# Second attention: the blocks of a transposed quad that stay in their band copied by Pool

## The chip, the cores and the metric

One core of one Trainium2 chip. The metric is the device time of one execution in microseconds (us); the time of a kernel is the median of its runs.

## The reference

Two transformer layers in float32 on x of shape (2, 1024, 128): a causal attention with 16 heads of 8, a linear layer in frequency space, a second attention without a mask, and a mixture of experts, each after a layer norm and added to x. The change lies in the second attention alone: 16 heads of 64 over 1024 tokens, for each of the two batches.

```python
q = hidden_states @ Wq
k, v = jnp.split(hidden_states @ Wkv, 2, axis=-1)
scores = jnp.einsum('bid,bjd->bij', q, k) * scale
probs = jax.nn.softmax(scores, axis=2)
out = jnp.einsum('bij,bjd->bid', probs, v)
return _batch_to_heads(out, heads) @ Wo + bo
```

## The kernel before

The second attention (`full_attention`) works through 16 steps, one for each pass of two heads (8) and batch (2). A step has 16 units: 2 halves of the queries (blocks) x 2 heads x 4 tiles of 128 queries. A unit is one tile of 128 queries against all 1024 keys of one head. The four tiles of one head and half are a quad, so a step has four quads (units 0 to 3, 4 to 7, 8 to 11, 12 to 15) and a block is two of them.

For each unit u, five things are done, each by another engine, and each engine runs its own list in a fixed order:

- TensorE makes the scores (128 x 1024) by two half products each of a high and a low part of the keys (lines 876, 877), into one of three score slots; it is two units ahead of VectorE.
- VectorE takes the negated row maximum (line 950), one unit ahead.
- ScalarE makes the exponentials and their row sums into `probs` (line 1049).
- VectorE transposes `probs` in 32 x 32 pieces into `turned` (line 960). Such a transpose leaves each piece in its own band of 32 partitions, so the large transpose needs the pieces moved between bands.
- When the quad's four units are transposed, 16 blocks of 32 partitions x 1024 numbers (128 KB each) go from `turned` to `probsT`: block (a, c) goes from band a to band c of the partitions. SyncE issues the eight DMAs with a = 0 and 1 (`place_quad`, line 829), Pool the eight with a = 2 and 3 (`place_part_of_quad`, line 1094). `turned` has two buffers (TURNED) and `probsT` three (RING).

The values matmuls (line 889) read `probsT`. For a block they are run by TensorE over three units: those of the first block of a step (units 0 to 7) in units 12, 13 and 14, those of its second block in units 4, 5 and 6 of the next step. In each unit TensorE first makes the scores of unit u + 2, then the values, then a sixth of the next step's projections if one is due (after units 2, 4, 6, 9, 11, 15).

Waits that the change touches: TensorE waits ahead of a block's first values matmul until all 16 DMAs of both its quads have landed; VectorE waits ahead of the first transpose of a quad until the DMAs of the quad two before have landed, since it writes into that buffer of `turned`.

What else stands in the queues around the quads: SyncE copies parts of the next step's keys between halves of the partitions (`copy_keys`, line 820, four DMAs after unit 2's and four after unit 4's projection, each time after VectorE's low part, line 969) and loads weights after unit 7 in every other step (line 813). Pool makes the low part of the queries' projections (`low`, line 1102, two instructions after unit 6 and two after unit 11) and, in every other step, that of the weights (line 1084, unit 8). All of these stand in one order with the quads of their engine.

Of the kernel before, what the change touches and what calls it, by code (L numbers as in the profile page):

```python
# [665 lines left out]
class FullPlan:  # L666
# [16 lines left out]
    VALUES_AT = [[], [], [], [], [0, 1, 2], [3, 4, 5], [6, 7], [], [], [], [], [], [0, 1, 2], [3, 4, 5], [6, 7], []]  # L683
    LOAD_AT, SPLIT_AT = 7, 8

    def unit(self, u):

        s, i = divmod(u, self.PER_STEP)
        qb, i = divmod(i, self.PER_BLOCK)
        return s, qb, i // TPB, i % TPB  # L690
# [56 lines left out]
def full_attention(nc, T, name, bias_row, wo):  # L747
    plan = FullPlan()
# [5 lines left out]
    with ExitStack() as ctx:  # L754
        sb = lambda n, s, d=F32: ctx.enter_context(nc.sbuf_tensor(f"{name}_{n}", s, d))
        sem = lambda n: ctx.enter_context(nc.semaphore(f"{name}_{n}"))
# [19 lines left out]
        v_products, v_taken, keys_in = sem("v_products"), sem("v_taken"), sem("keys_in")  # L776
        scores_ready, max_ready, probs_ready = sem("scores_ready"), sem("max_ready"), sem("probs_ready")
        turned_ready, quad_in = sem("turned_ready"), [sem(f"quad_in{i}") for i in range(plan.RING)]
        quad_in_pool = [sem(f"quad_in_pool{i}") for i in range(plan.RING)]
        values_done, inv_ready, wide_ready = sem("values_done"), sem("inv_ready"), sem("wide_ready")  # L780
        spread_ready, spread_taken, attn_ready = sem("spread_ready"), sem("spread_taken"), sem("attn_ready")
# [25 lines left out]
        @block.sync  # L807
        def _(sp):
            def load_weights(g):
                if g >= 2:  # L810
                    sp.wait_ge(v_taken, (2 * (g - 2) + 2) * (plan.PIECES - plan.QK))
                    sp.wait_ge(w_lo_ready, g - 1)
                sp.dma_start(w[g % 2][:], T["l1_w"][g]).then_inc(w_in[g % 2], 16)

            def copy_keys(s, half):
                columns = slice(half * HALF, (half + 1) * HALF)
                sp.wait_ge(k_taken, plan.KEYS * s + half + 1)
                for h, rows in enumerate(HALVES):
                    for part in (k_hi, k_lo):
                        sp.dma_start(part[HALVES[1 - h], s % BATCH, h, columns].bitcast(F32),  # L820
                                     part[rows, s % BATCH, h, columns].bitcast(F32)).then_inc(keys_in, 16)

            def place_quad(m):
                sp.wait_ge(turned_ready, QUAD * (m + 1))
                if m >= plan.RING:
                    sp.wait_ge(values_done, (m - plan.RING) // L1_PER + 1)
                for a in range(2):
                    for c in range(4):
                        sp.dma_start(in_place(m, a, c), as_turned(m, a, c)).then_inc(quad_in[m % plan.RING], 16)

            for half in range(QB):
                copy_keys(0, half)
            for u in range(U):
                if (g := plan.weights_at(u, plan.LOAD_AT)) is not None:
                    load_weights(g)
                if (made := plan.piece_at(u)) is not None and made[1] < QB:
                    copy_keys(*made)
                if u % QUAD == QUAD - 1:
                    place_quad(u // QUAD)

        @block.tensor
        def _(pe):
# [37 lines left out]
            def values(n, k):  # L880
                s = n // QB
                if k == 0:
                    for m in (L1_PER * n, L1_PER * n + 1):
                        pe.wait_ge(quad_in[m % plan.RING], 128 * (m // plan.RING + 1))
                        pe.wait_ge(quad_in_pool[m % plan.RING], 128 * (m // plan.RING + 1))
                    pe.wait_ge(v_taken, (plan.PIECES - plan.QK) * (s + 1))
                    wait(pe, attn_ready, n)
                for h, rows in enumerate(HALVES):
                    last = nc.tensor.matmul(out_ps[rows, :], v[:, s % BATCH, k, rows],  # L889
                                            probsT[:, (L1_PER * n + h) % plan.RING, :, k, :], start=k == 0, stop=k == KT - 1)  # L890
                if k == KT - 1:
                    last.then_inc(values_done, 1)
# [51 lines left out]
        @block.vector  # L944
        def _(dve):
            def maximum(u):
                dve.wait_ge(scores_ready, u + 1)
                i = u % plan.PER_STEP
                wait(dve, probs_ready, u - plan.PER_STEP + 1)
                nc.vector.tensor_reduce(neg_max[:, i:i + 1], scores[:, u % plan.SLOTS, :], axis=AX.X, op=ALU.max,  # L950
                                        negate=True).then_inc(max_ready, 1)

            def turn(u):
                m, t = divmod(u, QUAD)
                dve.wait_ge(probs_ready, u + 1)
                if t == 0 and m >= plan.TURNED:
                    before = m - plan.TURNED
                    dve.wait_ge(quad_in[before % plan.RING], 128 * (before // plan.RING + 1))
                    dve.wait_ge(quad_in_pool[before % plan.RING], 128 * (before // plan.RING + 1))
                nc.vector.transpose(turned[:, m % plan.TURNED, :, :, t, :],  # L960
                                    probs[:, u % plan.PROBS, :].rearrange("p (k c i) -> p c k i", c=4, i=32)).then_inc(turned_ready, 1)

            def low(s, n, bank):
                columns, is_key = piece(n)
                b = s % BATCH
                dve.wait_ge(qk_hi, L1_PER * (plan.QK * s + n + 1))
                for h, rows in enumerate(HALVES):
                    if is_key:
                        last = nc.vector.tensor_tensor(k_lo[rows, b, h, columns], bank[rows, :],
                                                       k_hi[rows, b, h, columns].bitcast(F32), ALU.subtract)  # L970
                    else:
                        last = nc.vector.scalar_tensor_tensor(q[HALVES[1 - h], b, h, columns], bank[rows, :], L1_SCALE,
                                                              q[rows, b, h, columns].bitcast(F32), ALU.mult, ALU.subtract)
                last.then_inc(k_taken if is_key else q_taken, 1)

            def invert(n):
                dve.wait_ge(probs_ready, plan.PER_BLOCK * (n + 1))
                wait(dve, wide_ready, n)
                nc.vector.reciprocal(inv[:], sums[:, n % 2, :]).then_inc(inv_ready, 1)

            def divide(n):
                dve.wait_ge(values_done, n + 1)
                dve.wait_ge(spread_taken, n + 1)
                wait(dve, mix_ready, n)
                nc.vector.tensor_tensor(attnT[:], out_ps[:], inv_sb[:], ALU.mult).then_inc(attn_ready, 1)

            def add_mix(n):
                dve.wait_ge(mix_ready, n + 1)
                dve.wait_ge(x_biased, 1)
                s, qb = divmod(n, QB)  # L990
                first = s % BATCH * KT + qb * TPB
                tiles = slice(first, first + TPB)
                nc.vector.tensor_tensor(T["x"][:, tiles, :], T["x"][:, tiles, :], side[:].rearrange("p (t d) -> p t d", d=P),
                                        ALU.add).then_inc(mix_added, 1)

            for n in range(plan.QK):
                if not plan.low_on_pool(n):
                    low(0, n, first_bank(n))
            maximum(0)
            for u in range(plan.END):  # L1000
                n, i = divmod(u, plan.PER_BLOCK)
                if u + 1 < U:
                    maximum(u + 1)
                if u < U:
                    turn(u)
                if i == 1 and 1 <= n <= plan.BLOCKS:
                    invert(n - 1)
                if (n := plan.divide_at(u)) is not None:
                    divide(n)
                if (n := plan.add_at(u)) is not None:  # L1010
                    add_mix(n)
                if 0 < u <= U and (made := plan.piece_at(u - 1)) is not None and made[1] < plan.QK and (
                        not plan.low_on_pool(made[1])):
                    low(*made, side[:])
# [66 lines left out]
        def _(pool):  # L1081
# [6 lines left out]
            def place_part_of_quad(m):  # L1088
                pool.wait_ge(turned_ready, QUAD * (m + 1))
                if m >= plan.RING:  # L1090
                    pool.wait_ge(values_done, (m - plan.RING) // L1_PER + 1)
                for a in (2, 3):
                    for c in range(4):
                        nc.gpsimd.dma_start(in_place(m, a, c), as_turned(m, a, c)).then_inc(quad_in_pool[m % plan.RING], 16)  # L1094

            def low(s, n):
                columns, is_key = piece(n)
# [470 lines left out]
```

## Time and profile before

| | |
|---|---|
| runs | 1510.02, 1509.79, 1506.97 us; median 1509.79 |
| profiled execution | 1505.26 us, its span 1503.5 us |
| mean granted TensorE clock | 0.943 |
| busy | PE 1296.5 (86%), DVE 1244.5 (83%), ACT 815.9 (54%), POOL 472.5 (31%) |
| DMA issues of the quads | SyncE 512, Pool 512, 128 KB each |

How to read it: PE is TensorE's matmuls, PEld its weight loads, DVE VectorE, ACT ScalarE, POOL GpSimd, SP SyncE, and SPq SyncE's DMA queue. L829 is line 829. In a timeline, a row gives the start and the length in us, the engine, the line, the operation, out<-in and the number of instructions merged into the row; in brackets stands how long the engine was idle before it and what ended that. A DMA row is the issuing, not the transfer. The second attention runs from about 400 to 1180 us of the span.

### The profile page before, as it was taken

To read this page: it belongs to the slowest core of one execution; us is meant where nothing else is said; L and a number is where in the kernel's file an instruction comes from. 1 tells how busy PE (TensorE), PEld (TensorE's weight loads), DVE (VectorE), ACT (ScalarE), POOL (GpSimd) and SP (SyncE) were. 2 spreads that over 40 slices of the span, in tenths; PEclk is the share of its full clock that TensorE was granted. 3 is DMA by queue.
4 is the path that set the end of the run, shared out by engine and by line. 5 is a ranking of instruction groups with operands and counts; after the bars stand their busy time and mean duration, and the time that the engine had idled before them with its cause. 6 is when DMAs were issued, how large, how long until landed. Compare 5 with 4: busy or idle time off the path is not lost. (4 is left out here: it accounts for less than half of the span.)

```text
span 1503.5 us, 20234 instructions
## 1 busy us (share of the span) xinstructions
PE 1296.5 (86%) x6408; PEld 783.9 (52%) x6408; DVE 1244.5 (83%) x2059; ACT 815.9 (54%) x1356; POOL 472.5 (31%) x733
## 2 busy tenths in 40 slices
PE   6999999995678888889888888989887569999998
PEld 3444444444444545445454544545453358888886
DVE  6878878825589988899888989898987469999998
ACT  2166666651556656565556646565553236566665
POOL 4312121211344434444444435543343001111110
PEclk9989999976689999999999999999999669999999
DMA  6601000000188877888888887887877139666762
GB/s 190 231 30 30 30 30 30 2 1 1 43 212 216 202 183 191 204 201 205 197 203 207 200 191 188 209 218 186 198 196 192 45 74 186 154 156 146 162 150 70
DMA packets 82090, 216.54 MB, mean 144 GB/s; under 512 B 22080, under 2 KB 31936, under 8 KB 77824
## 3 DMA queue, kind: packets, MB, share of 16 engines
q1 hardware_dynamic: 57264, 148.04, 39.7%
q0 software_dynamic: 24576, 67.14, 18.9%
q8 instruction: 52, 0.85, 0.2%
q14 instruction: 54, 0.44, 0.1%
q10 hardware_dynamic: 144, 0.07, 0.0%
HBM read 54.07 MB, written 9.96 MB: 43 GB/s over the span
## 5 line engine op out<-in xcount | busy, mean ns | idle before, releaser
L1049 ACT ACTIVATE a_probs<-a_scores,a_neg_max 128x1024 f32<-128x1024 f32 x256 | 284.7, 1113 | 189.4 <-DVE a_neg_max L950 188.6
L950 DVE TENSOR_REDUCE a_neg_max<-a_scores 128x1 f32<-128x1024 f32 x256 | 308.6, 1205 | 67.0 <-PE a_scores L877 65.9
L1094 POOL DMA_DIRECT2D a_probsT<-a_turned x512 | 248.6, 493 | 284.9 <-DVE a_turned L960 235.8
L960 DVE STREAM_TRANSPOSE a_turned<-a_probs 128x1024 f32<-128x1024 f32 x256 | 315.3, 1232 | 26.8 <-ACT a_probs L1049 13.7
L889 PE MATMUL a_out_ps<-a_probsT,a_v 128*64 128x512 f32 x1024 | 255.0, 631 | 54.9 <-DMA a_probsT<-a_turned 53.6
L876 PE MATMUL a_scores<-a_k_hi,a_q 128*128 128x512 f32 x512 | 219.8, 429 | 26.0 <-ACT a_probs L1049 22.1
L579 ACT ACTIVATE a_probsT<-a_slots 128x1024 f32<-128x1024 f32 (+1 forms) x192 | 153.4, 810 | 113.1 <-PE a_slots L401 111.7
L877 PE MATMUL a_scores<-a_k_lo,a_q 128*128 128x512 f32 x512 | 205.0, 400 | 0.0
L889 PEld LDWEIGHTS a_out_ps<-a_probsT,a_v 128*64 128x64 f32 x1024 | 73.6, 143 | 188.1 <-issue 188.1
L876 PEld LDWEIGHTS a_scores<-a_k_hi,a_q 128*128 128x128 f32 x512 | 98.6, 193 | 95.5 <-ACT a_probs L1049 41.3
L1368 ACT ACTIVATE silu<-gate 128x512 f32<-128x512 f32 x132 | 79.0, 599 | 100.1 <-PE gate L1324 100.1
L1102 POOL TENSOR_TENSOR a_q<-a_copy,a_q 64x512 fp32r<-64x512 f32 x64 | 81.5, 1273 | 151.8 <-ACT a_copy L1035 148.9
L1397 POOL TENSOR_TENSOR moe_w_lo<-moe_w,moe_w_hi 128x384 fp32r<-128x384 f32 x33 | 42.6, 1292 | 275.2 <-ACT moe_w_hi L1363 275.2
L1424 DVE TENSOR_TENSOR h_lo<-h,h_hi 128x512 fp32r<-128x512 f32 x132 | 113.7, 862 | 0.1
L877 PEld LDWEIGHTS a_scores<-a_k_lo,a_q 128*128 128x128 f32 x512 | 98.9, 193 | 16.1
L1408 DVE TENSOR_TENSOR gated<-silu,up 128x512 f32<-128x512 f32 x132 | 89.4, 678 | 8.3 <-ACT silu L1368 4.8
L513 DVE TENSOR_REDUCE a_partial<-a_slots 128x2 f32<-128x1024 f32 x64 | 77.2, 1221 | 19.2 <-PE a_slots L389 19.2
L401 PE MATMUL a_slots<-a_q,a_k 64*128 64x512 f32 (+3 forms) x384 | 86.4, 449 | 7.2 <-DVE a_wide L523 5.4
L415 PE MATMUL a_out_ps<-a_probsT,a_v 128*32 128x512 f32 (+3 forms) x768 | 88.1, 532 | 5.1 <-ACT a_out_sb L590 3.9
L638 POOL TENSOR_SCALAR_AFFINE_SELECT a_probsT<-a_probsT 128x512 f32<-128x512 f32 x64 | 40.6, 635 | 161.7 <-ACT a_probsT L579 161.7
L1419 DVE TENSOR_TENSOR h<-gated,moe_comb 128x512 f32<-128x512 f32 x128 | 87.3, 682 | 2.6 <-DMA moe_comb<-comb_dram 2.6
L1373 ACT ACTIVATE h_hi<-h 128x512 fp32r<-128x512 f32 x132 | 82.7, 626 | 6.0 <-DVE h L1419 5.8
(193 smaller groups left out, 2201.7 us busy)
## 6 DMA issues: line engine op xcount, KB each, us to landing
a_probsT<-a_turned POOLq DMA_DIRECT2D x512, 128.0 KB, 4.5
a_probsT<-a_turned SPq DMA_DIRECT2D x512, 128.0 KB, 4.3
moe_comb<-comb_dram SPq DMA_DIRECT2D x64, 512.0 KB, 6.4
a_k_hi<-a_k_hi SPq DMA_DIRECT2D x64, 128.0 KB, 2.9
a_k_lo<-a_k_lo SPq DMA_DIRECT2D x64, 128.0 KB, 3.1
moe_w<-moe_w_dram SPq DMA_DIRECT2D x33, 192.0 KB, 4.7
a_q<-stacks_dram SPq DMA_DIRECT2D x32, 128.0 KB, 2.7
a_k<-stacks_dram SPq DMA_DIRECT2D x8, 512.0 KB, 3.9
```

Source lines behind the costliest of these rows:

```text
L415: last = nc.tensor.matmul(out_ps[rows_of(h), q0:HALF], v[:, s % 2, kt, rows_of(h)], probsT[:, i % plan.RING, h, 0:HALF - q0], start=kt == ...
L579: nc.scalar.activation(probsT[:, i % plan.RING, p::2, 0:n], slots[:, slot_of[False, b], :, 0:n], ACT.Exp).then_inc(exp_taken, 1)
L876: nc.tensor.matmul(out, rows, k_hi[:, s % BATCH, h, c:c + HALF], start=True, stop=False)
L877: last = nc.tensor.matmul(out, rows, k_lo[:, s % BATCH, h, c:c + HALF], start=False, stop=True)
L889: last = nc.tensor.matmul(out_ps[rows, :], v[:, s % BATCH, k, rows], probsT[:, (L1_PER * n + h) % plan.RING, :, k, :], start=k == 0, stop= ...
L950: nc.vector.tensor_reduce(neg_max[:, i:i + 1], scores[:, u % plan.SLOTS, :], axis=AX.X, op=ALU.max, negate=True).then_inc(max_ready, 1)
L960: nc.vector.transpose(turned[:, m % plan.TURNED, :, :, t, :], probs[:, u % plan.PROBS, :].rearrange("p (k c i) -> p c k i", c=4, i=32)).th ...
L1049: nc.scalar.activation(probs[:, u % plan.PROBS, :], scores[:, u % plan.SLOTS, :], ACT.Exp, bias=neg_max[:, j:j + 1], accum_out=sums[:, n % ...
L1094: nc.gpsimd.dma_start(in_place(m, a, c), as_turned(m, a, c)).then_inc(quad_in_pool[m % plan.RING], 16)
L1408: nc.vector.tensor_tensor(gated[:, u % 2, :], silu[:, u % 2, :], up[:, u % 2, :], ALU.mult).then_inc(gated_ready, 1)
L1419: nc.vector.tensor_tensor(h[:, u % 3, :], gated[:, u % 2, :], comb[:, c % COMB, g * HALF:(g + 1) * HALF], ALU.mult).then_inc(h_ready, 1)
L1424: nc.vector.tensor_tensor(h_lo[:, u % H, :], h[:, u % 3, :], h_hi[:, u % H, :].bitcast(F32), ALU.subtract).then_inc(h_lo_ready, 1)
```

## The change

Of the 16 blocks of a quad, the four with a = c stay in their band of partitions. Pool copies those with four tensor copies; the other twelve are moved by DMA, eight issued by SyncE and four by Pool. Pool issues its four DMAs first, then runs its four copies and waits for them. TensorE and VectorE wait for the copies as well as for the DMAs.

```diff
+    AWAY = [(a, c) for a in range(4) for c in range(4) if a != c]
+    BY_SYNC = 8
...
+        band_kept = sem("band_kept")
...
-                for a in range(2):
-                    for c in range(4):
-                        sp.dma_start(in_place(m, a, c), as_turned(m, a, c)).then_inc(quad_in[m % plan.RING], 16)
+                for a, c in plan.AWAY[:plan.BY_SYNC]:
+                    sp.dma_start(in_place(m, a, c), as_turned(m, a, c)).then_inc(quad_in[m % plan.RING], 16)
...
                         pe.wait_ge(quad_in[m % plan.RING], 128 * (m // plan.RING + 1))
-                        pe.wait_ge(quad_in_pool[m % plan.RING], 128 * (m // plan.RING + 1))
+                        pe.wait_ge(quad_in_pool[m % plan.RING], 64 * (m // plan.RING + 1))
+                        pe.wait_ge(band_kept, 4 * (m + 1))
...
                     dve.wait_ge(quad_in[before % plan.RING], 128 * (before // plan.RING + 1))
-                    dve.wait_ge(quad_in_pool[before % plan.RING], 128 * (before // plan.RING + 1))
+                    dve.wait_ge(quad_in_pool[before % plan.RING], 64 * (before // plan.RING + 1))
+                    dve.wait_ge(band_kept, 4 * (before + 1))
...
-                for a in (2, 3):
-                    for c in range(4):
-                        nc.gpsimd.dma_start(in_place(m, a, c), as_turned(m, a, c)).then_inc(quad_in_pool[m % plan.RING], 16)
+                for a, c in plan.AWAY[plan.BY_SYNC:]:
+                    nc.gpsimd.dma_start(in_place(m, a, c), as_turned(m, a, c)).then_inc(quad_in_pool[m % plan.RING], 16)
+                for a in range(4):
+                    nc.gpsimd.tensor_copy(in_place(m, a, a), as_turned(m, a, a)).then_inc(band_kept, 1)
+                pool.wait_ge(band_kept, 4 * (m + 1))
```

## Rows read from the trace of the kernel before

**Rows 1.** Busy time by stretch, one step: PE, PEld, DVE, ACT, POOL; clock, DMA, GB/s.
```profile
695.70:743.80 48.10, 40.79 (x188) 22.88 (x188) 42.19 (x43) 27.98 (x50) 21.66 (x37) 1.00 0.83 201
```

**Rows 2.** Waits of DVE, 435 to 1165 us: total us, times, longest us.
```profile
DVE a_neg_max L950 <- PE a_scores L877: 56.8, 58, 2.3
...
DVE a_k_lo L969 <- ACT a_k_hi L1030: 5.7, 5, 1.6
```

**Rows 3.** Line 889, the values matmuls: idle time before them, us and times.
```profile
  DMA a_probsT<-a_turned: 53.6, 29
```

**Rows 4.** Timeline of PE: first values matmuls of four blocks.
```profile
648.87 4.49 PE L889 MATMUL a_out_ps<-a_probsT,a_v 128*64 128x512 f32 x12 [1.35 <-DMA a_probsT<-a_turned]
...
674.05 1.51 PE L889 MATMUL a_out_ps<-a_probsT,a_v 128*64 128x512 f32 x6 [0.31 <-DMA a_probsT<-a_turned]
...
722.23 1.08 PE L889 MATMUL a_out_ps<-a_probsT,a_v 128*64 128x512 f32 x4 [3.07 <-DMA a_probsT<-a_turned]
...
770.02 1.51 PE L889 MATMUL a_out_ps<-a_probsT,a_v 128*64 128x512 f32 x6 [2.50 <-DMA a_probsT<-a_turned]
```

**Rows 5.** Timeline of DVE: the transpose of unit 3 in six steps.
```profile
408.09 1.22 DVE L960 STREAM_TRANSPOSE a_turned<-a_probs 128x1024 f32<-128x1024 f32 x1
...
647.23 1.23 DVE L960 STREAM_TRANSPOSE a_turned<-a_probs 128x1024 f32<-128x1024 f32 x1
...
694.43 1.22 DVE L960 STREAM_TRANSPOSE a_turned<-a_probs 128x1024 f32<-128x1024 f32 x1
...
742.60 1.23 DVE L960 STREAM_TRANSPOSE a_turned<-a_probs 128x1024 f32<-128x1024 f32 x1
...
790.41 1.23 DVE L960 STREAM_TRANSPOSE a_turned<-a_probs 128x1024 f32<-128x1024 f32 x1
...
1124.77 1.22 DVE L960 STREAM_TRANSPOSE a_turned<-a_probs 128x1024 f32<-128x1024 f32 x1
```

**Rows 6.** Busy time by stretch, around the values of 648.87 us.
```profile
649.32:652.73 3.41, 3.41 (x10) 1.21 (x8) 3.35 (x4) 1.21 (x2) 3.28 (x7) 0.50 0.80 200
```

**Rows 7.** Timeline of SyncE's queue: the quads of units 3 and 7.
```profile
700.06 7.37 SPq L829 DMA_DIRECT2D a_probsT<-a_turned  x8
...
710.71 6.18 SPq L829 DMA_DIRECT2D a_probsT<-a_turned  x8
```

**Rows 8.** Timeline of Pool in the same step.
```profile
709.16 2.61 POOL L1102 TENSOR_TENSOR a_q<-a_copy,a_q 64x512 fp32r<-64x512 f32 x2 [9.36 <-ACT a_copy L1035]
712.07 3.90 POOL L1094 DMA_DIRECT2D a_probsT<-a_turned  x8 [0.30 <-POOL a_q L1102]
```

**Rows 9.** SyncE's issues of two quads (ns; first and last start) and their landings.
```profile
L829 SPq DMA_DIRECT2D a_probsT<-a_turned x8: 549/591/732, 806.1 to 810.7; - x8
...
DMA to landing us min/median/max: 2.5/2.6/3.9
...
L829 SPq DMA_DIRECT2D a_probsT<-a_turned x8: 507/594/1540, 732.8 to 738.3; - x8
...
DMA to landing us min/median/max: 2.3/5.5/6.8
```

**Rows 10.** Three lines of Pool: ns min/median/max, first and last start, form.
```profile
L638 POOL TENSOR_SCALAR_AFFINE_SELECT a_probsT<-a_probsT x64: 634/634/636, 71.9 to 340.7; 128x512 f32<-128x512 f32 x64
...
L1102 POOL TENSOR_TENSOR a_q<-a_copy,a_q x64: 1256/1272/1298, 390.2 to 1111.4; 64x512 fp32r<-64x512 f32 x64
...
L1111 POOL TENSOR_TENSOR x<-x,bo_sb x1: 4559/4559/4559, 396.2 to 396.2; 128x2048 f32<-128x2048 f32 x1
```

**Rows 11.** Timeline of PE: the last block's values.
```profile
1170.79 7.43 PE L889 MATMUL a_out_ps<-a_probsT,a_v 128*64 128x512 f32 x24 [9.14 <-DMA a_probsT<-a_turned]
```

**Rows 12.** Line 829, SyncE's quad DMAs: who waited for them, us and times.
```profile
  PE a_out_ps L889: 45.6, 22
```

**Rows 13.** One line each of DVE and Pool: ns min/median/max, starts, form.
```profile
L960 DVE STREAM_TRANSPOSE a_turned<-a_probs x256: 1220/1230/1248, 401.3 to 1158.6; 128x1024 f32<-128x1024 f32 x128
...
L1397 POOL TENSOR_TENSOR moe_w_lo<-moe_w,moe_w_hi x33: 989/1291/2129, 1206.8 to 1480.6; 128x384 fp32r<-128x384 f32 x33
```

## The prediction

> **What bounds the kernel now.** I read the page first, then the second attention alone, since the diff touches nothing else. In one typical step of it (one of 16, 48.1 us) VectorE is busy 42.2 us, TensorE 40.8, Pool 21.7, and the DMA engines are in use 83% of the time [rows 1]. Busy shares of 88 and 85% say that no engine is quite the bound; the step runs on VectorE plus what VectorE is made to wait. The table of VectorE's waits says for what: 56.8 us in 58 waits for scores from TensorE [rows 2]. TensorE in its turn waited 53.6 us in 29 waits at the first values matmul of a block, for the copies into a_probsT [rows 3]. So most of VectorE's idle time is handed on from late copies.
>
> A step is 16 units, four quads. The values of the first two quads start in unit 12, those of the last two in unit 4 of the next step. Look at unit 12 in three steps in a row: the matmuls found their data 0.31, 3.07 and 2.50 us late [rows 4]. The same steps, from the transpose of unit 3 to that of the next step, took 47.20, 48.17 and 47.81 us [rows 5]. Step less wait gives 46.89, 45.10 and 45.31: in the last two the wait comes back one for one. The first has another cost. Its unit 4 waited 1.35 us for the quads before, and its 12 matmuls then took 4.49 us [rows 4], because for 3.41 us TensorE was granted 0.50 of its clock, the 1.2 GHz level [rows 6]; VectorE next waited for a projection (five such waits in the stage, the second row of [rows 2]). That cost about 46.89 - 45.2 = 1.7 us. The base of a step without a late copy is thus 45.2 us. Fifteen steps lasted 1124.77 - 408.09 = 716.7 us, 47.8 each [rows 5].
>
> Why are the copies late? SyncE issues its eight of the quad of unit 3 over 7.37 us, starts those of unit 7 only at 710.71 [rows 7], and Pool, held by its half of a projection (2.61 us), starts its eight at 712.07 and issues until 715.97 [rows 8]; the values began at 722.23. The transfers slow each other: where SyncE's eight ran ahead of Pool's, the last was issued 4.6 us after the first and landed 2.5 to 3.9 us after its issue; with both at once it took 5.5 us, and landings took up to 6.8 us [rows 9].
>
> **The change, part by part.** *Four DMAs of 16 go.* SyncE still issues eight, Pool four: 4 x 0.4875 (3.90 / 8, [rows 8]) = 1.95 us less issuing per quad, and a quarter less for the DMA engines to carry. By [rows 9] SyncE's issue then approaches the price without Pool beside it. For unit 3's quad I take 8/7 x 4.6 = 5.3 instead of 7.37, so the queue behind it (four key copies, on some steps a weight load, then unit 7's quad) moves up by 2.1 us: 710.71 becomes 708.6. Eight more issues put the last at 713.2, and it lands by 717.1 at 3.9 us. With the old landing of 6.8 us it would be 720.0, which is the upper end.
>
> *Four Pool copies per quad come in,* each 32 partitions x 1024. No row has that shape. Pool's one-input operation on 512 elements takes 634 ns, its two-input one 1272 ns on 512 and 4559 ns on 2048 [rows 10]. The two latter give 2.14 ns an element and 176 ns fixed; with that fixed part the one-input price is 0.894 ns an element, so 1024 cost 1.09 us. Ends: 1.27 us (634 doubled), 2.37 us (two-input line), and 0.27 us if four copies in four bands ran side by side. The two halves of [rows 8] sit on disjoint partitions and took 2.61 us, twice one, so I count them in a row: 4 x 1.09 = 4.4 us. A copy has one input and I take the value beside the one-input row. The Trainium skill (GPSIMD Engine Reference, 4.1 Engine selection) says the same in general: GpSimd is about twice as slow on two inputs and near line rate on one. The traced rows, 634 against 1272 ns, agree; by the two-input rate the copies of a quad would take 9.5 us, which is the fourth case below.
>
> *On the path.* In the step of 722.23 TensorE stood ready at 722.23 - 3.07 = 719.16. Pool now: 712.07 + 1.95 + 4.4 + 0.3 (its semaphore gap, [rows 8]) = 718.7. SyncE: 717.1. Both are before 719.16, so the 3.07 us go. A copy price up to 1.21 us is hidden; at 1.98 nothing is won. At 1.27 us, 0.2 us a step is lost.
>
> *What queues behind.* Pool's work per quad grows from 3.9 to 6.6 us; per step 4 x 6.7 + 2 x 2.61 = 32 of 45 us, so Pool does not become the bound. Behind the copies stand only the second projection half (after unit 11), first read in the next step's unit 8, over 20 us on, and every other step's weight split (1 us), used a step later. The new wait at the end of the copies is on Pool's own last copy; nothing else stands behind it. The added waits on band_kept, on TensorE and VectorE, sit beside the DMA ones: here the copies end 1.6 us after SyncE's landings, still before TensorE is ready. A transfer from SyncE to Pool or back is a change of address alone: 8 and 4 instead of 8 and 8.
>
> *Unit 4's wait.* SyncE's quad of 732.8 [rows 9] had Pool beside it: its last issue of 738.3 becomes 737.5 and lands some 2 us sooner than before, more than the 1.35 us that unit 4 waited [rows 4]. In the 45.10 and 45.31 such a wait lies under VectorE's own work, so I count no direct gain, but with them goes the idle stretch before the half-clock windows.
>
> *Sum.* (47.8 - 45.2) x 15 = 39 us, of which 5 x 1.7 = 8.5 hang on the clock. At the end, TensorE waited 9.14 us for the last quad, with no other work left in the stage [rows 11]; a landing 2 us sooner gains as much. Against it I put 2 us for waits that show once these are gone. 39 + 2 - 2 = 39. The profiled execution took 1505.26 us (1503.5 of span and 1.8 around it), so 1466; the runs' median is 1509.79, 4.5 above it, so **1471 us**.
>
> **The rivals.**
> 1. As summed: 1471, own range 1460 to 1480. Chance 0.50.
> 2. The copies land in time, but the half-clock windows stay (TensorE is idle 7 us a step, [rows 1], and idle merely moves), or the copies take 1.27 us (0.2 x 15 = 3): gain 39 - 8.5 - 3 = 27.5, **1482**. Chance 0.24. For it: the windows came in five steps of 15, though nearly every step has a late copy, so a wait alone does not decide.
> 3. SyncE's eight stay last. Of the 53.6 us of waits [rows 3], 45.6 were put down to SyncE's copies [rows 12]; if fewer transfers don't let these through sooner, only the other 8 are won: **1502**. Against it: the set in [rows 9] that was done at most 8.5 us after its first issue, Pool's coming later. Chance 0.15, some 0.06 of it within 0.2%.
> 4. The other side: copies at the two-input price, 2.37 us. Then 712.07 + 1.95 + 9.5 + 0.3 = 723.8, after the 722.23 of now, and Pool's step is 4 x 11.75 + 5.2 = 52.2 us against 47.8: Pool sets the pace, +4.4 x 16 = 70, **1580**. It decides from 1.98 us a copy. Chance 0.07.
> 5. Pool and VectorE keep each other out: 256 copies of 1.09 us, 41% of them meeting a transpose (1.23 us of each 2.98 us unit), half a copy lost each time: 256 x 0.41 x 0.55 = 58 us, 39 - 58 = -19, **1529**. Against it: 256 transposes took 1220 to 1248 ns, although Pool's two-input work ran 64 times in the stage [rows 13]. Chance 0.04. In the Trainium skill (SBUF — State Buffer, Who interferes with whom) the two share a pair of ports that one of them locks, though only against a VectorE instruction with two SBUF inputs or in a two-port mode. The second row of [rows 13], 989 to 2129 ns for one Pool form late in the kernel where VectorE's h_lo reads two SBUF tiles, fits that; by it this stage has no clash.
>
> **How the numbers follow.** 0.2% of this kernel, 3 us, is about what a measurement can tell from no change. Faster: 0.50 + 0.24 + 0.09 = 0.83; same 0.06; slower 0.07 + 0.04 = 0.11. The range 1455 to 1500 holds cases 1 and 2 with the copy price between 0.27 and 1.5 us, and reaches toward case 3; it leaves out about 0.19.
>
> **What would show it.** In the changed profile: Pool copies x256 near 1.1 us; SyncE's eight in about 5.3 us after unit 3; the waits of values for a_probsT near zero but for the last; steps of 45 us; few half-clock windows; transposes still 1.23 us. Wrong if a copy takes over 1.5 us, if SyncE's landings stay at 5 to 7 us, or if the waits come back at another place of TensorE's or VectorE's order.

## The result, and the profile after

The changed kernel took 1433.31 us, median of four runs (1426.14 to 1439.78), against 1509.9 us before: a ratio of 0.9496, 95% interval 0.9435 to 0.9556. The forecast was 1471 us, with a range from 1455 to 1500. The direction came as forecast; the gain, 77 us, was nearly twice the forecast 39.

The profiled execution took 1439.78 us, its span is 1438.0 us (before 1503.5). It is the slowest of its four runs, and the traces show 65.5 of the 77 us. Four groups of the page's table of lines (busy us, mean ns | idle before, and what ended most of it):

```profile
L954 DVE TENSOR_REDUCE a_neg_max<-a_scores 128x1 f32<-128x1024 f32 x256 | 307.4, 1201 | 38.6 <-PE a_scores L880 37.6
L965 DVE STREAM_TRANSPOSE a_turned<-a_probs 128x1024 f32<-128x1024 f32 x256 | 314.9, 1230 | 2.7 <-ACT a_probs L1054 1.7
L1100 POOL COPY a_probsT<-a_turned 32x1024 f32<-32x1024 f32 x256 | 265.4, 1037 | 13.6
L893 PE MATMUL a_out_ps<-a_probsT,a_v 128*64 128x512 f32 x1024 | 244.4, 609 | 9.0 <-DMA a_probsT<-a_turned 8.8
```

The values matmuls wait 8.8 us for copies, against 53.6 [rows 3], and 7 of these are the very last wait of the stage. The transposes still take 1.23 us [rows 13] beside 256 Pool copies of 1.04 us. VectorE's wait for scores fell from 65.9 us on the page of before to 37.6.

The steps, by the transpose of unit 3 in VectorE's timeline:

```profile
408.50 1.22 DVE L965 STREAM_TRANSPOSE a_turned<-a_probs 128x1024 f32<-128x1024 f32 x1
...
672.02 1.23 DVE L965 STREAM_TRANSPOSE a_turned<-a_probs 128x1024 f32<-128x1024 f32 x1
...
715.74 1.22 DVE L965 STREAM_TRANSPOSE a_turned<-a_probs 128x1024 f32<-128x1024 f32 x1
...
1066.33 1.22 DVE L965 STREAM_TRANSPOSE a_turned<-a_probs 128x1024 f32<-128x1024 f32 x1
```

A step takes 715.74 - 672.02 = 43.72 us, and fifteen take 1066.33 - 408.50 = 657.8, where they took 716.7 [rows 5]: 58.9 of the 65.5 us that the span lost. Nearly all of the remaining 6.6 comes after the last of these marks. The last quad's wait is 6.96 us in the row below instead of 9.14 [rows 11], and VectorE's waits for scores and exponentials in the last step came down from 6.2 to 2.3 us: before, a stretch at half clock lay right behind the last mark (granted clock 0.51 from 1123.7 to 1130.5 us), and the changed kernel has none there.

```profile
1106.21 7.50 PE L893 MATMUL a_out_ps<-a_probsT,a_v 128*64 128x512 f32 x24 [6.96 <-DMA a_probsT<-a_turned]
```

One step, as in [rows 1]: VectorE's 41.9 us of work now nearly fill its 43.7, and the DMA share fell from 0.83 to 0.70.

```profile
672.00:715.70 43.70, 40.51 (x190) 22.59 (x188) 41.91 (x43) 28.05 (x50) 30.59 (x37) 1.00 0.70 173
```

The queues of that step, as in [rows 7] and [rows 8]: SyncE, Pool and the first values matmuls of units 4 and 12 in the timeline.

```profile
676.79 2.79 PE L893 MATMUL a_out_ps<-a_probsT,a_v 128*64 128x512 f32 x12
...
677.07 5.22 SPq L832 DMA_DIRECT2D a_probsT<-a_turned  x8
...
685.50 2.61 POOL L1109 TENSOR_TENSOR a_q<-a_copy,a_q 64x512 fp32r<-64x512 f32 x2 [5.42 <-ACT a_copy L1040]
685.59 4.99 SPq L832 DMA_DIRECT2D a_probsT<-a_turned  x8
688.40 1.98 POOL L1098 DMA_DIRECT2D a_probsT<-a_turned  x4 [0.29 <-POOL a_q L1109]
690.43 4.32 POOL L1100 COPY a_probsT<-a_turned 32x1024 f32<-32x1024 f32 x4
...
695.36 2.80 PE L893 MATMUL a_out_ps<-a_probsT,a_v 128*64 128x512 f32 x12
```

SyncE issues unit 3's quad in 5.22 us (7.37 before, [rows 7]). Pool's copies of unit 7's quad end at 694.75, and unit 12's values start at 695.36 with no wait: 0.6 us later. Neither of the two values rows has idle time for copies.

What VectorE still waits for is best seen against the step of before that began at 694.43 [rows 5]. First TensorE's wait at unit 4 in that step, then all of VectorE's waits, before:

```profile
695.98 2.79 PE L889 MATMUL a_out_ps<-a_probsT,a_v 128*64 128x512 f32 x12 [1.25 <-DMA a_probsT<-a_turned]
...
708.17 1.23 DVE L950 TENSOR_REDUCE a_neg_max<-a_scores 128x1 f32<-128x1024 f32 x1 [0.38 <-PE a_scores L877]
710.20 1.25 DVE L960 STREAM_TRANSPOSE a_turned<-a_probs 128x1024 f32<-128x1024 f32 x1 [0.81 <-ACT a_probs L1049]
722.11 1.25 DVE L960 STREAM_TRANSPOSE a_turned<-a_probs 128x1024 f32<-128x1024 f32 x1 [1.52 <-DMA a_probsT<-a_turned]
726.19 1.22 DVE L950 TENSOR_REDUCE a_neg_max<-a_scores 128x1 f32<-128x1024 f32 x1 [0.57 <-PE a_scores L877]
730.43 1.23 DVE L950 TENSOR_REDUCE a_neg_max<-a_scores 128x1 f32<-128x1024 f32 x1 [1.87 <-PE a_scores L877]
733.42 1.23 DVE L950 TENSOR_REDUCE a_neg_max<-a_scores 128x1 f32<-128x1024 f32 x1 [0.61 <-PE a_scores L877]
```

and after:

```profile
703.56 1.23 DVE L954 TENSOR_REDUCE a_neg_max<-a_scores 128x1 f32<-128x1024 f32 x1 [1.03 <-PE a_scores L880]
706.55 1.23 DVE L954 TENSOR_REDUCE a_neg_max<-a_scores 128x1 f32<-128x1024 f32 x1 [0.62 <-PE a_scores L880]
```

VectorE's 5.76 us of waits became 1.65. Its first two of before, 0.38 + 0.81 = 1.19 us in the units around 8, are the ones that the prediction had left standing; they come 12 us after TensorE's wait at unit 4.

### The profile page after: what moved, and what is told of

Read it like the earlier page. It is cut to its first block and busy times, and to the rows that moved or that the text cites. A ratio compares the mean times of both kernels' runs of the same rounds, so it can differ in the third digit from the quotient of the medians.

```text
span 1438.0 us, 20366 instructions
## 1 busy us (share of the span) xinstructions
PE 1281.2 (89%) x6408; PEld 776.6 (54%) x6408; DVE 1239.8 (86%) x2059; ACT 816.6 (57%) x1356; POOL 615.7 (43%) x733
## 5 line engine op out<-in xcount | busy, mean ns | idle before, releaser
L954 DVE TENSOR_REDUCE a_neg_max<-a_scores 128x1 f32<-128x1024 f32 x256 | 307.4, 1201 | 38.6 <-PE a_scores L880 37.6
L1100 POOL COPY a_probsT<-a_turned 32x1024 f32<-32x1024 f32 x256 | 265.4, 1037 | 13.6
L893 PE MATMUL a_out_ps<-a_probsT,a_v 128*64 128x512 f32 x1024 | 244.4, 609 | 9.0 <-DMA a_probsT<-a_turned 8.8
L879 PE MATMUL a_scores<-a_k_hi,a_q 128*128 128x512 f32 x512 | 219.3, 428 | 22.2 <-ACT a_probs L1054 18.3
L1098 POOL DMA_DIRECT2D a_probsT<-a_turned x256 | 125.9, 498 | 133.7 <-issue 93.2
L1404 POOL TENSOR_TENSOR moe_w_lo<-moe_w,moe_w_hi 128x384 fp32r<-128x384 f32 x33 | 42.7, 1295 | 269.2 <-ACT moe_w_hi L1370 269.2
L893 PEld LDWEIGHTS a_out_ps<-a_probsT,a_v 128*64 128x64 f32 x1024 | 66.7, 138 | 137.4 <-issue 137.4
```

Source lines behind the costliest of these rows:

```text
L879: nc.tensor.matmul(out, rows, k_hi[:, s % BATCH, h, c:c + HALF], start=True, stop=False)
L1100: nc.gpsimd.tensor_copy(in_place(m, a, a), as_turned(m, a, a)).then_inc(band_kept, 1)
```

## The experiments

The question was why the step came to 43.7 us and not to the 45.2 that the prediction had read out of [rows 4] and [rows 5]. Theory A: TensorE's wait at unit 4, which the prediction had called covered, reaches VectorE too, as the 1.19 us around unit 8. Theory B, the prediction's: only unit 12's wait counts, and what is missing comes from elsewhere. Each ratio below is to runs of the kernel before on the same chip.

**Half of the quads, first pair.** Quads 0 and 1 as in the change, 2 and 3 as before.

```diff
+    KEPT = (0, 1)
+
+    def kept(self, m):
+        return m % 4 in self.KEPT
...
```

The DMAs, the copies and the waits of each quad follow `kept`.

> Only quads 0 and 1 of a step (units 0 to 7, whose values run in unit 12) are moved the new way; quads 2 and 3 go as before, 16 DMAs. Theory A (late values cost VectorE one for one in both places, unit 12 and unit 4): the unit-12 waits go, the 1.2 us at unit 4 stay and come back as about 1.2 us of VectorE waits around unit 8; steps near 44.9 us, 1455 to 1465 us. Theory B (as predicted: only the unit-12 wait counts): as fast as the full change, about 1435 us.

Measured: 1468.04 us, ratio 0.9779 (0.9743 to 0.9814). One of its steps, 488.85 to 533.95, 45.10 us; its unit-4 values, VectorE's waits around unit 8, and the idle total of the values line:

```profile
490.45 1.94 PE L910 MATMUL a_out_ps<-a_probsT,a_v 128*64 128x512 f32 x8 [1.30 <-DMA a_probsT<-a_turned]
```

```profile
488.85 1.22 DVE L983 STREAM_TRANSPOSE a_turned<-a_probs 128x1024 f32<-128x1024 f32 x1
...
502.65 1.22 DVE L971 TENSOR_REDUCE a_neg_max<-a_scores 128x1 f32<-128x1024 f32 x1 [0.45 <-PE a_scores L896]
504.69 1.25 DVE L983 STREAM_TRANSPOSE a_turned<-a_probs 128x1024 f32<-128x1024 f32 x1 [0.81 <-ACT a_probs L1072]
...
533.95 1.22 DVE L983 STREAM_TRANSPOSE a_turned<-a_probs 128x1024 f32<-128x1024 f32 x1
```

```profile
  DMA a_probsT<-a_turned: 31.3, 16
```

Of these 16 waits, 14 stand at unit 4, one at unit 12 of the first step and one at the last quad; the other steps have none at unit 12. The step shown is 45.1 us, the base of the prediction almost to the tenth. So that base was the step without unit 12's wait but with unit 4's: 1.30 us at unit 4, 1.26 around unit 8, 1.4 us over the 43.7 of the full change. That speaks for theory A. Five of the steps after the first had a stretch at half clock and took 46.7 to 47.4 us, which theory A's sum did not count; the total is 3 us above its range. All fifteen steps took 685.2 us (400.49 to 1085.73): 31.4 less than before and 27.4 more than in the full change.

**Half of the quads, second pair.** The same with `KEPT = (2, 3)`.

> Only quads 2 and 3 of a step (units 8 to 15, whose values run in unit 4 of the next step) are moved the new way; quads 0 and 1 go as before. Theory A: the 1.2 us at unit 4 go and with them VectorE's waits around unit 8, 15 x 1.2 = 17 us, and with the half-clock stretches up to 8 more: 1485 to 1493 us, the unit-12 waits stay. Theory B: within 8 us of before, 1502 to 1510.

Measured: 1506.65 us, ratio 1.0025 (0.9998 to 1.0051): no gain. The number is the one that theory B gave; theory A's sum was wrong here. The unit-4 values of a step and VectorE's start of unit 12 (timeline), then the idle total of the values line:

```profile
543.04 2.80 PE L910 MATMUL a_out_ps<-a_probsT,a_v 128*64 128x512 f32 x12
```

```profile
569.41 1.25 DVE L983 STREAM_TRANSPOSE a_turned<-a_probs 128x1024 f32<-128x1024 f32 x1 [0.94 <-DMA a_probsT<-a_turned]
```

```profile
  DMA a_probsT<-a_turned: 45.1, 16
```

Unit 4 no longer waits, but of the 45.1 us, 38.3 lie in 15 waits at unit 12. Before, the 53.6 us of [rows 3] were 18.3 at unit 4, 26.1 at unit 12 and the 9.14 of the last quad. The units around 8 lie between the end of quad 1 and unit 12. Time saved there brings TensorE to unit 12 sooner, but not quad 1's copies, so the wait there takes it up. The steps at full clock show it: the two that this kernel has after its first took 47.2 and 47.9 us, where the seven of before took 46.3 to 48.9.

```profile
542.80:590.00 47.20, 40.71 (x190) 22.73 (x188) 42.12 (x43) 27.63 (x49) 25.08 (x36) 1.00 0.72 178
839.50:887.40 47.90, 40.70 (x190) 22.74 (x188) 42.17 (x44) 27.68 (x49) 25.06 (x36) 1.00 0.71 176
```

The other twelve had a stretch at half clock (six before), and in this trace the fifteen steps took 15 us more than in that of before (398.27 to 1129.90), though the stage also began 9.8 us earlier. Why the clock fell more often is not shown. The two waits do not add; unit 12's covers unit 4's. Taking away both gains 77 us, taking away one gains 37 or nothing.

**Unit 4 made late alone.** In the full change Pool makes quad 3's copies twice.

```diff
...
+                if m % 4 == 3:
+                    for a in range(4):
+                        nc.gpsimd.tensor_copy(in_place(m, a, a), as_turned(m, a, a)).then_inc(band_first, 1)
+                    pool.wait_ge(band_first, 4 * (m // 4 + 1))
```

> The full change, but Pool makes the four copies of quad 3 (units 12 to 15) twice, so its part ends about 10.9 us after the quad's last transpose, where TensorE stands ready for unit 4's values at 10.1. Theory A: a wait of 0.8 to 1 us at unit 4 and as much of VectorE's waits around unit 8; +12 to +15 us on the full change, more if the clock falls. Theory B: no difference.

Measured: 1473.5 us, ratio 0.9791 (0.9755 to 0.9827), some 40 us behind the full change, where theory A had 12 to 15 and more if the clock fell. Unit 4 waited 1.5 us instead of the expected 0.8 to 1, now for Pool:

```profile
449.78 2.79 PE L893 MATMUL a_out_ps<-a_probsT,a_v 128*64 128x512 f32 x12 [1.53 <-POOL a_probsT L1104]
```

VectorE's waits around unit 8 of that step (timeline), and four steps (busy us of PE, PEld, DVE, ACT, POOL; granted clock, DMA share, GB/s):

```profile
461.98 1.23 DVE L954 TENSOR_REDUCE a_neg_max<-a_scores 128x1 f32<-128x1024 f32 x1 [0.67 <-PE a_scores L880]
464.02 1.25 DVE L965 STREAM_TRANSPOSE a_turned<-a_probs 128x1024 f32<-128x1024 f32 x1 [0.81 <-ACT a_probs L1054]
```

```profile
448.00:493.30 45.30, 40.68 (x190) 22.74 (x188) 42.02 (x44) 27.63 (x49) 33.63 (x41) 1.00 0.67 163
493.30:540.30 47.00, 42.40 (x190) 23.24 (x188) 42.12 (x43) 28.02 (x50) 34.68 (x42) 0.96 0.66 161
540.30:585.70 45.40, 40.76 (x190) 22.75 (x188) 42.13 (x44) 27.71 (x50) 33.72 (x41) 1.00 0.67 162
585.70:632.70 47.00, 42.35 (x189) 23.25 (x188) 42.10 (x43) 28.03 (x49) 34.68 (x42) 0.96 0.66 162
```

1.53 us late, 0.67 + 0.81 = 1.48 us of waits around unit 8, 1.6 us more than 43.7 per step: about one for one. In every second step the clock also falls, for 1.7 us more, though the wait is the same in all. The fifteen steps took 31.4 us more than in the full change (404.57 to 1093.79), the last quad's wait 3.7 us more. So lateness alone, with the DMAs untouched, makes as much as the first half lacks of the full change (ratio 0.9779). Theory B has fallen.

**No copies.** The twelve DMAs, without Pool's copies after the first three quads.

```diff
...
-                for a in range(4):
-                    nc.gpsimd.tensor_copy(in_place(m, a, a), as_turned(m, a, a)).then_inc(band_kept, 1)
-                pool.wait_ge(band_kept, 4 * (m + 1))
+                if m < plan.RING:
+                    for a in range(4):
+                        nc.gpsimd.tensor_copy(in_place(m, a, a), as_turned(m, a, a)).then_inc(band_kept, 1)
+                    pool.wait_ge(band_kept, 4 * (m + 1))
```

From the fourth quad on, the same-band blocks of `probsT` hold old data.

> The twelve DMAs of the full change, but the same-band copies are left out after the first three quads (their data stays old). Theory A and B: the copies are hidden on Pool, within 3 us of the full change. Rival (Pool's copies hold VectorE or the values up somewhere): faster than the full change by over 5 us.

Measured: 1430.18 us, ratio 0.9514 (0.9488 to 0.954), within the noise of the full change. VectorE's wait for scores (435 to 1082 us) is what it was, about 1.6 us a step:

```profile
DVE a_neg_max L954 <- PE a_scores L880: 24.2, 30, 1.0
```

The 265 us of copies cost nothing that these runs can tell.

**Fewer bytes alone.** The kernel before, with its four same-band DMAs cut to 16 columns.

```diff
+        def part(ap, m, a, c):
+            return ap[:, :16] if a == c and m >= plan.RING else ap
...
-                        sp.dma_start(in_place(m, a, c), as_turned(m, a, c)).then_inc(quad_in[m % plan.RING], 16)
+                        sp.dma_start(part(in_place(m, a, c), m, a, c), part(as_turned(m, a, c), m, a, c)).then_inc(quad_in[m % plan.RING], 16)
...
```

Pool's issues change likewise; the rest of these blocks keeps old data.

> The kernel before, 16 DMAs a quad issued 8 and 8, no Pool copies, but the four same-band DMAs carry 16 of 1024 columns after the first three quads (the rest of their data stays old). If the gain comes from the quarter fewer bytes on the DMA engines: landings and waits near those of the full change, 1433 to 1450 us. If it comes from Pool issuing four instead of eight: near before, 1490 to 1505.

Measured: 1455.59 us, ratio 0.9674 (0.9626 to 0.9721), between the two ranges expected. The values line's idle total, and Pool's issues of quad 1 in one step:

```profile
  DMA a_probsT<-a_turned: 21.1, 14
```

```profile
507.86 3.94 POOL L1097 DMA_DIRECT2D a_probsT<-a_turned  x8 [0.30 <-POOL a_q L1105]
```

Unit 4's waits are gone, unit 12's are about 1 us each. So most of the gain, some 52 of 77 us, is the quarter fewer bytes. What makes up the rest is not settled. Pool issues for 3.94 us here and for 1.98 in the change, but the trace puts 6.6 us of the waits down to Pool's transfers, in 7 waits, and 14.5 us, in the other 7, to SyncE's, 7.4 of these at the last quad. SyncE's eight issues after unit 3 took 6.17 us in the step shown, where the change has 5.22. The bytes went from both queues alike; that transfers on one queue slow those of the other is read from [rows 9], where SyncE's landings took 2.6 us ahead of Pool's transfers and 5.5 beside them (medians). This agrees with the Trainium skill (DMA: Bandwidth & Descriptors, Rules for kernel authors): DMAs of all issuing engines run on the same 16 DMA engines.

**Six and six.** The twelve DMAs shared evenly.

```diff
-    BY_SYNC = 8
+    BY_SYNC = 6
...
```

The waits for the two queues follow, 96 and 96 instead of 128 and 64.

> The full change with the twelve DMAs issued six by SyncE and six by Pool. Since TensorE and VectorE no longer wait for the copies but for the last quad: within 5 us of the full change, either way. If SyncE's queue still set a pace: faster by over 5 us.

Measured: 1453.08 us, ratio 0.9664 (0.9616 to 0.9712): 20 us behind eight and four, a miss. The values line now waits for Pool's copies; Pool in one step, and in another:

```profile
  POOL a_probsT L1100: 18.1, 16
```

```profile
514.13 2.95 POOL L1098 DMA_DIRECT2D a_probsT<-a_turned  x6 [0.29 <-POOL a_q L1109]
517.12 4.32 POOL L1100 COPY a_probsT<-a_turned 32x1024 f32<-32x1024 f32 x4
...
647.47 1.02 POOL L1098 DMA_DIRECT2D a_probsT<-a_turned  x2 [0.29 <-POOL a_q L1109]
651.25 1.94 POOL L1098 DMA_DIRECT2D a_probsT<-a_turned  x4 [2.76 <-issue]
```

Two more issues push the copies back by 1 us. In the full change 0.6 us lay between the last copy and the values, and 0.35 of it is needed (here the copies end at 521.44 and the waiting values start at 521.79), so the margin was about 0.26 us by that. Quad 1's values wait 0.64 us or so in most steps. In two steps Pool's issuing also stopped for 2.76 us after its second DMA, for nothing that the profile shows (the last row); the values waited 3.4 and 3.6 us there, and these two steps took 47.2 and 49.9 us instead of 44.4. The last thing to finish at unit 12 is Pool, as the prediction had it (718.7 against 717.1), and nothing is left over.

**Two tries at the last 1.65 us.** The full change with the first block's values spread over more units; the first (the end of the list of key tiles by unit):

```diff
-    VALUES_AT = ... [0, 1, 2], [3, 4, 5], [6, 7], []]
+    VALUES_AT = ... [0, 1], [2, 3], [4, 5], [6, 7]]
```

> The full change with the values of a step's first block spread evenly over units 12 to 15 (2, 2, 2, 2 key tiles instead of 3, 3, 2, 0). The 1.07 us that VectorE still waits for scores in unit 15 of every step should go if TensorE is behind there for the values it has in units 12 to 14: steps 42.7 us, 16 us faster than the full change. Rival: the lag moves to unit 0 or to the division that waits for the last values: no gain or slower.

Measured: 1429.57 us, ratio 0.95 (0.9459 to 0.954); most steps 43.48 us instead of the expected 42.7. The second, with 2, 3, 2 and 1:

> As the run before, but 2, 3, 2, 1 key tiles in units 12 to 15. If the lag is TensorE's load ahead of unit 16's scores, about 0.9 of the 1.07 us go (one key tile is 0.93 us): 13 us faster than the full change; if unit 15 has no room, less.

Measured: 1424.87 us, ratio 0.9483 (0.9437 to 0.9529); steps 43.48 us again. VectorE's waits in one step of it:

```profile
519.31 1.23 DVE L954 TENSOR_REDUCE a_neg_max<-a_scores 128x1 f32<-128x1024 f32 x1 [0.17 <-PE a_scores L880]
522.30 1.22 DVE L954 TENSOR_REDUCE a_neg_max<-a_scores 128x1 f32<-128x1024 f32 x1 [0.61 <-PE a_scores L880]
525.78 1.23 DVE L954 TENSOR_REDUCE a_neg_max<-a_scores 128x1 f32<-128x1024 f32 x1 [0.53 <-PE a_scores L880]
```

The 1.03 us of unit 15 became 0.17 there and 0.53 two units on: the lag moved, as the rival of the first try said. The full change and the second version were run once more, five times each.

> The full change once more, beside the next run on one chip. If the spread of its first four runs (1426 to 1440) comes from ahead of the second attention: steps of the second attention again 43.7 us, the total anywhere in 1424 to 1440.

> The full change with 2, 3, 2, 1 key tiles in units 12 to 15, once more beside the full change on one chip. Steps 43.5 against 43.7 us: 3 to 4 us faster. If the earlier difference of medians (8 us) was the version's own: 8 us faster.

Measured: the full change 1429.04 us, ratio 0.9494 (0.9474 to 0.9514); the spread version 1430.48 us, ratio 0.9505 (0.9485 to 0.9524). The 0.2 us that a step is shorter, some 3.6 us in all, don't show in the times. The full change's steps were 43.7 us in this trace too, and its transposes began at 397.2 us of the span instead of 401.7: part of what its totals vary by is made before the stage.

## Why the prediction was wrong

- *Late copies are what VectorE's idle time comes from*: right. Fewer bytes alone gave most of the gain, and lateness made by hand took some 40 of the 77 us away again.
- *Unit 12's wait comes back one for one; base 45.2 us a step*: right for that wait. The first-pair kernel, without it, has steps of 45.1 us at full clock, and its fifteen steps gained 31.4 us; the sum without the clock's 8.5 is 30.5.
- *Unit 4's wait "lies under VectorE's own work, so I count no direct gain"*: this is the step that failed. It was read from a difference between steps that all had that wait: a cost that every step pays alike stays in the base when only the other wait is subtracted. It showed as 1.19 us around unit 8, some four units and 12 us after the wait. Made late by hand by 1.53 us, unit 4 lengthened each step by 1.6. The sum put nothing for it; with unit 12's wait gone, it and the half-clock stretches that came with it measured 27.4 us. The term 47.8 - 45.2 should have been 47.8 - 43.9 on average (657.8 / 15), so the fifteen steps gained 58.9 us, not 39.
- *5 x 1.7 us for the clock*: of the right kind and size. Six steps of before, the first aside, had such a stretch, not five; the twice-copied kernel pays 1.7 us in each step that the clock falls in. In the change they are gone, and rival 2 with them; from the transpose of unit 3 in the second step to that in the last the granted clock is 1.00:

```profile
453.50:1066.30 612.80, 566.92 (x2631) 316.11 (x2629) 586.82 (x589) 389.15 (x678) 419.84 (x510) 1.00 0.68 171
```

- *2 us held back for waits that show later*: none showed. The 1.03 and 0.62 us that VectorE still waits stood in the step of before as 1.87 and 0.61. The tail gained as forecast, 9.14 to 6.96 us.
- *Copies at 1.09 us, in a row, hidden on Pool*: 1.037 us, 4.32 for four, hidden. The margin at unit 12 was put at 719.16 - 718.7 = 0.5 us; by the six-and-six run it is about 0.26.
- *SyncE's quad of unit 3 in 5.3 us*: 5.22, and 5.10 to 6.14 over fifteen steps. Rival 3 (SyncE stays last) fell with that, and rivals 4 and 5 with the copies' 1.04 us and the transposes' unchanged 1.23.

## What to carry to other kernels

To find what a step would cost without a wait, look for every wait that all steps share, too; comparing steps among themselves only prices what differs between them. Waits along one chain can cover each other: removing unit 4's alone gave nothing, unit 12's alone 37 us, and both 77, so try halves and the whole. A transfer between the same partitions is work that an idle engine can do, and its bytes are then gone from every other transfer's way.

## What the runs showed of the hardware

- Pool copies 32 partitions x 1024 float32 in 1037 ns (mean of 256), and VectorE's transposes beside it keep their 1.23 us. The Trainium skill (GPSIMD Engine Reference, 3.1 Elementwise) gives 1.03 cycles an element for simple bodies; at its 1.2 GHz that is an estimate of 0.88 us for 1024, and the trace has 0.16 us more for the whole instruction.
- With the same wait of 1.5 us at unit 4 in every step, the granted clock fell in every second one (0.96 against 1.00 over the step), and cost 1.7 us each time.
- SyncE's issuing itself got faster when Pool issued four transfers beside it instead of eight: its eight DMAs after unit 3 took 7.36 to 8.69 us in fourteen of fifteen steps before (5.77 in the other), and 5.10 to 6.14 in the change.
